# Hi and lo responsibilities gathered into the same columns, and bias rows multiplied with 128 rows

### What does this kernel compute?

```python
# block 1: x + L0(groupnorm(x)); three rounds of expectation-maximisation with K = 32 bases
x = einsum('oc,bchw->bohw', conv1_w, x) + conv1_b
m = mu
for _ in range(3):
    z = softmax(matmul(x_t, m), axis=2)          # 1024 pixels x 32 responsibilities
    z_ = z / (EPS + z.sum(axis=1, keepdims=True))
    m = _l2norm(matmul(xf, z_), axis=1)          # the gather
rec = relu(matmul(m, z.transpose(0, 2, 1)))
out = batchnorm(einsum('oc,bchw->bohw', conv2_w, rec))
# block 2: x + L1(groupnorm(x)); all are 1x1 convolutions
g_x, theta_x, phi_x = conv(g_w, g_b), conv(theta_w, theta_b), conv(phi_w, phi_b)
y = matmul(matmul(theta_x, phi_x) / N, g_x)
z = batchnorm(conv(w_w, w_b)(y)) + x
```

### What does the change do?

The hi image is multiplied by hi and by lo responsibilities in two matmuls of 32 columns that add into the same 32 columns of PSUM, instead of one of 64 columns. `mean_v` then has no two sums to add: it divides once, copies the quotient to fp16 and subtracts. The bias matmul takes 128 rows, of which those past row 63 are zero.

```diff
-        brow = sb("brow", [64, 2 * C], F16)
+        brow = sb("brow", [P, 2 * C], F16)
...
-        vsum_ps, vf_ps, m_ps = (ps[:, 0, a:a + CT * K2].rearrange("p (c k) -> p c k", c=CT) for a in (128, 256, 384))
-        v_ps = ps[:, 1, 0:2 * CT * K2].rearrange("p (c i q k) -> p c i q k", c=CT, i=PAIR, q=2)
+        vf_ps, m_ps = (ps[:, 0, a:a + CT * K2].rearrange("p (c k) -> p c k", c=CT) for a in (128, 256))
+        v_ps = ps[:, 1, 0:CT * K2].rearrange("p (c i k) -> p c i k", c=CT, i=PAIR)
...
-                nc.vector.tensor_scalar(brow[:, :], browf[0:64, :], S_W, None, ALU.mult).then_inc(vec_w.sem, 1)
+                nc.vector.tensor_scalar(brow[:, :], browf[:, :], S_W, None, ALU.mult).then_inc(vec_w.sem, 1)
...
                 dve.wait_ge(*pe_em(e, f"v{r}"))
-                nc.vector.tensor_reduce(vsum_ps.rearrange("p c (i k) -> p (c i) k", i=PAIR),
-                                        v_ps.rearrange("p c i q k -> p (c i) k q"), AX_X, ALU.add).then_inc(vec_em.sem, 1)
-                dve.wait_ge(*vec_em(e, f"vsum{r}"))
-                per_mass = imass[:, :].unsqueeze(1).to_broadcast([P, CT, K2])
-                nc.vector.tensor_tensor(vh[:, :, :], vsum_ps, per_mass, ALU.mult).then_inc(vec_em.sem, 1)
-                nc.vector.tensor_tensor(vf_ps, vsum_ps, per_mass, ALU.mult).then_inc(vec_em.sem, 1)
+                nc.vector.tensor_tensor(vf_ps, v_ps.rearrange("p c i k -> p c (i k)"),
+                                        imass[:, :].unsqueeze(1).to_broadcast([P, CT, K2]), ALU.mult).then_inc(vec_em.sem, 1)
                 dve.wait_ge(*vec_em(e, f"v{r}"))
+                nc.vector.tensor_copy(vh[:, :, :], vf_ps).then_inc(vec_em.sem, 1)
+                dve.wait_ge(*vec_em(e, f"vhi{r}"))
                 nc.vector.tensor_tensor(vl[:, :, :], vf_ps, vh[:, :, :], ALU.subtract).then_inc(vec_em.sem, 1)
...
-                            last = nc.tensor.matmul(v_ps[:, ct, i, :, :], xth[:, CT * i + ct, tile, :],
-                                                    zz[:, i, tile, 0:2, :], start=False, stop=tile == NT - 1,
-                                                    skip_group_check=True)
+                            for q in range(2):
+                                last = nc.tensor.matmul(v_ps[:, ct, i, :], xth[:, CT * i + ct, tile, :],
+                                                        zz[:, i, tile, q, :], start=False,
+                                                        stop=tile == NT - 1 and q == 1, skip_group_check=True)
...
-                nc.tensor.matmul(ps[:, 4 + j % 2, :], sixteens[0:64, :], brow[:, :], start=True, stop=False,
+                nc.tensor.matmul(ps[:, 4 + j % 2, :], sixteens[:, :], brow[:, :], start=True, stop=False,
```

More of the change, by code:

```diff
@@ L235, in base_names @@
         def base_names(r):
-            return [n + str(r) for n in ("mass", "imass", "ratio", "vsum", "vhi", "v", "vlo", "u0", "u1", "sq", "ny", "nyy",
+            return [n + str(r) for n in ("mass", "imass", "ratio", "v", "vhi", "vlo", "u0", "u1", "sq", "ny", "nyy",
                                          "norm", "den", "iden", "mhi", "m", "mlo")]
@@ L1277, in gather @@
                         for ct in range(CT):
-                            nc.tensor.matmul(v_ps[:, ct, i, 0, :], xtl[:, CT * i + ct, tile, :], zz[:, i, tile, 0, :],
+                            nc.tensor.matmul(v_ps[:, ct, i, :], xtl[:, CT * i + ct, tile, :], zz[:, i, tile, 0, :],
                                              start=i == tile == ct == 0, stop=False, skip_group_check=True)
```

### What did one profiled run look like?

One profiled execution on the slowest core, in us unless ns is written; L12 is line 12 of the kernel. 1 busy time (PEld: TensorE's weight loads), 2 busy tenths in 40 slices (PEclk: granted clock), 3 DMA queues, 4 the chain that ended last, 5 costly groups with the idle time before them and its releaser, 6 DMA issues. The chain is left out here.

```text
span 669.5 us, 17825 instructions
## 1 busy us (share of the span) xinstructions
PE 543.5 (81%) x7434; PEld 369.2 (55%) x7434; DVE 518.8 (77%) x1393; ACT 372.9 (56%) x564; POOL 158.3 (24%) x99
## 2 busy tenths in 40 slices
PE   0254657588999899989998899889997998899886
PEld 0143545355576566656765666666665675444543
DVE  5657759867889887988799888889898888867532
ACT  4414626563686567854885388637774524455242
POOL 0600400151205220430235021602061200221120
PEclk9996658788999899998999999999999899999889
DMA  6660190174018700790049204940293004201012
GB/s 261 89 227 1 26 275 18 64 128 188 2 32 185 259 2 3 199 295 13 2 159 242 106 2 142 192 174 2 59 204 119 2 6 154 95 32 64 32 63 95
DMA packets 80240, 70.53 MB, mean 105 GB/s; under 512 B 67616, under 2 KB 67616, under 8 KB 80032
## 3 DMA queue, kind: packets, MB, share of 16 engines
q1 hardware_dynamic: 80160, 69.39, 37.0%
HBM read 35.83 MB, written 16.78 MB: 79 GB/s over the span
## 5 line engine op out<-in xcount | busy, mean ns | idle before, releaser
L410 POOL TENSOR_TENSOR x_l<-x,x_h 128x1024 f16<-128x1024 f32 x32 | 68.9, 2154 | 86.1 <-ACT x_h L537 84.8
L428 POOL TENSOR_TENSOR x_l<-xs,x_h 128x1024 f16<-128x1024 f32 (+1 forms) x32 | 69.0, 2171 | 77.3 <-ACT x_h L524 77.3
L529 ACT ACTIVATE x<-x,gshift,gscale 128x1024 f32<-128x1024 f32 x32 | 39.5, 1234 | 57.4 <-DVE gshift L863 57.4
L999 DVE SCALAR_TENSOR_TENSOR pg_l<-ps,pg_h 128x512 f16<-128x512 f32 x64 | 43.7, 683 | 34.2 <-ACT pg_h L477 34.1
L477 ACT ACTIVATE pg_h<-ps 128x512 f16<-128x512 f32 x64 | 37.7, 595 | 52.6 <-PE ps L1234 52.6
L1228 PE MATMUL ps<-wpg_h,x_h 128*128 128x256 f16 x256 | 63.0, 284 | 0.0
L1228 PE MATMUL ps<-wpg_l,x_h 128*128 128x256 f16 x256 | 62.3, 282 | 0.0
L1228 PE MATMUL ps<-x_h,a_h 128*128 128x512 f16 x128 | 49.1, 384 | 6.0 <-DVE a_h L1022 5.9
L404 POOL TENSOR_TENSOR rstd<-gv,minus_half 128x2 f32<-128x2 f32 x16 | 11.2, 698 | 170.8 <-DVE gv L827 170.8
L1228 PE MATMUL ps<-mp_h,x_h 128*128 128x32 f16 x768 | 42.0, 178 | 10.2 <-ACT x_h L524 8.9
L1228 PE MATMUL ps<-rec_h,w2t_h 128*128 128x512 f16 x128 | 49.1, 384 | 0.9 <-DVE x L991 0.6
(11 more groups left out here) (229 smaller groups left out, 1506.2 us busy)
## 6 DMA issues: line engine op xcount, KB each, us to landing
image<-x_dram SPq DMA_DIRECT2D x16, 1024.0 KB, 7.4
xres<-x_dram SPq DMA_DIRECT2D x16, 1024.0 KB, 6.7
out_dram<-pack SPq DMA_DIRECT2D x16, 512.0 KB, 6.2
out_dram<-ob SPq DMA_DIRECT2D x16, 512.0 KB, 4.3
pack<-pack_dram SPq DMA_DIRECT2D x1, 1280.0 KB, 12.0
pack<-pack_dram SPq DMA_DIRECT2D x1, 939.0 KB, 5.3
xt_h<-x_h SPq DMA_TRANSPOSE x16, 5.1
xt_l<-x_l SPq DMA_TRANSPOSE x16, 5.1
```

The lines of the kernel that those rows point to most:

```text
L410: nc.gpsimd.tensor_tensor(x1l[:, i, ct, :], x1[:, i, ct, :], x1h[:, i, ct, :], ALU.subtract).then_inc(pool_gn2.sem, 1)
L428: nc.gpsimd.tensor_tensor(xl[:, k, 0:n], xs[:, k, 0:n], xh[:, k, 0:n], ALU.subtract).then_inc(pool_gn1.sem, 1)
L529: nc.scalar.activation(x1[:, i, ct, :], x1[:, i, ct, :], ACT.Identity, bias=gshift2[:, ct:ct + 1], scale=gscale2[:, ct:ct + 1]).then_inc(a ...
L999: nc.vector.scalar_tensor_tensor(pl[:, 2 * j:2 * j + 2, :].rearrange("p t c -> p (t c)"), ps[:, 4 + j % 2, :], S_PHI / (S_XN * S_W), ph[:, ...
```

### How fast was the old version?

| what | before |
| --- | --- |
| time, median of 3 runs (lowest, highest) | 668.57 us (668.47, 670.22) |
| the profiled execution's own time | 671.44 us |
| its span in the profile | 669.5 us |
| TensorE matmuls, busy | 543.5 us (81%), 7434 instructions |
| weight loads, busy | 369.2 us (55%), 7434 instructions |
| VectorE, busy | 518.8 us (77%) |
| ScalarE, busy | 372.9 us (56%) |
| 380 to 450 us: TensorE, VectorE busy, granted clock | 64.14 us, 60.58 us, 1.00 |
| 35 to 100 us: TensorE, VectorE busy, granted clock | 35.42 us, 42.07 us, 0.71 |
| 309.30 to 311.00 us, a hi gather of 32 matmuls: granted clock | 0.50 |

### Did it help?

Change in run time: -0.33%.

| what | before | after |
| --- | --- | --- |
| time, median of 22 runs each (lowest, highest) | 669.96 us (668.21, 672.17) | 667.94 us (665.43, 671.07) |
| ratio, 95% interval | | 0.9967 (0.9953 to 0.9982) |
| the profiled execution's own time, its span | 671.44 us, 669.5 us | 668.72 us, 666.9 us |

A forecast was written before the change was run, and what follows sets the result against it. The prediction took TensorE to bound the kernel in the full pipeline. Gather +12 us, bias matmul -11 us and VectorE -3 us summed to -2 us: 666.5 us, between 660 and 673.

The forecast's parts named there:

- The case called likeliest: Whole kernel: faster by over 0.3%, chance 0.46, against 0.33 for within 0.3% and 0.21 for slower.
- The gather was forecast to add 12 us: TensorE, hi gather: 64 narrow matmuls last 0.7 us more, in 17 gathers; about seven at clock 0.50 cost nothing.
- The bias matmul was forecast to give back 11 us: TensorE: 128 rows save 0.2 us at each of 64 bias matmuls, 12.8 us, 11 counted as some follow waits.
- the first one: Full pipeline: TensorE, busy for 64.14 of 70 us, bounds the kernel, so changes in its program order mostly show.
- VectorE's part: mean_v: v_h about 0.2 us earlier per round, some 0.3 us of VectorE freed, 24 times; 3 of 5 to 7 us counted.
- The way to slower: Gathers at full clock: narrow matmuls lower the clock, about 0.8 us in each of ten, 675 us; slower had chance 0.21.
- the sum of -2 us: Whole kernel: 12 for the gather, minus 11 for the bias matmul, minus 3 for VectorE, giving 666.5 us.

### Why was the prediction right in its sum and not in its terms?

The main cause of the measured 0.33% is that two changes of TensorE's work nearly cancel and VectorE's shorter step tips the balance. With the bias matmul on 128 rows and nothing else changed the kernel took 663.96 us against 670.48 us (ratio 0.9902); with the rest of the change and the old bias rows it took 674.64 us (ratio 1.0061). The two ratios multiply to 0.9962, and the change measured 0.9967 (0.9953 to 0.9982). With both changes of TensorE's work but VectorE's step as before, the kernel was 2.5 us slower (ratio 1.0037). The case called likeliest, faster by over 0.3%, is only just met: the interval reaches from 0.18% to 0.47%.

**The gather was forecast to add 12 us**, 0.7 us in each of 17 gathers at full clock. On TensorE that is nearly what happened: in the traces the hi gathers take 29.1 us in all before and 39.9 us after, from the start of each to the next matmul with idle time taken off, and those at a granted clock of 0.50 went only from 1.70 to 1.74 us. A matmul of 32 columns with its own weights takes 25 ns (64 in 1.60 us), one of 64 columns 29 ns (32 in 0.93 us), so half the columns save almost nothing. The Trainium skill, "TensorE: Matmul & The Clock Gate", section "Back-to-back issue gap", says so: from 1 to 64 columns a matmul takes about 60 cycles, an issue floor of about 25 ns. The trace agrees at 32 columns, with 25.0 ns; at 64 it has 29 ns.

What the kernel paid for it was not one number. The split of the gather alone cost 5.2 us (ratio 1.0077); put on top of the 128 bias rows and the short `mean_v` it costs 13 us (667.94 us with all three parts, ratio 0.9967; ratio 0.9777 without the split). In a slot (three rounds of one pair, 70.13 us before at full clock) it costs 1.42 us alone and 1.69 us on top of the others (70.69 against 69.00 us), close to one another; the rest of the difference lies outside such slots.

**The bias matmul was forecast to give back 11 us** of 64 times 0.2 us. The kernel got 6.5 us with the bias rows alone and 6.3 us with them on top of the rest of the change (0.9967/1.0061 = 0.9907). On TensorE the term was sized well: the next matmul follows after 0.21 us instead of 0.32 us, the gap ahead closed too, and with the bias rows alone TensorE was busy for 11.4 us less (532.1 against 543.5 us). The Trainium skill, "TensorEngine Tiling (Array Packing)", section "Key Properties", states that changing the tiling mode drains TensorE. The trace fits this: before, the weight load of 64 rows starts 0.12 us after the last matmul ahead of it, and the next load of 128 rows 0.31 us after the bias matmul, where with 128 rows throughout each load starts within 0.01 us of the matmul ahead of it. What TensorE does in these gaps no run shows.

The step that failed is the first one, that what changes in TensorE's program order mostly shows in the time, and with it the size of the bias term. With the bias rows alone, a slot at full clock freed 1.45 us of TensorE and became 0.49 us shorter; the other 0.96 us came back as waits for other engines. Four waits grew by 0.2 us each, as much as one bias matmul gives back: that for VectorE's new bases `m` from 0.4 to 0.6 us, and those for ScalarE's responsibilities `zz` from 0.2 to 0.4, its output tile `pack` from 0.2 to 0.4 and its sums of squares (`junk`) from 0.3 to 0.5 us. In the changed kernel they are as long, within 0.1 us. Only behind the last gather did the gain pass whole: 3.9 us with the bias rows alone, of which the 16 bias matmuls there make 3.2. A busy share of 64 of 70 us was read as "bounded by TensorE", but the 6 us of waits end on other engines and grow when TensorE arrives sooner. For added work the step did hold: the split alone kept TensorE busy for 1.51 us more in such a slot, which became 1.42 us longer, with the four waits as before.

**VectorE's part was forecast at 3 us** of 5 to 7. Alone, with the lo product left out of the mean, it gave 3.3 us (ratio 0.9951); taken out of the change it cost 4.7 us (ratio 1.0037 without it). Here one size was off: the copy was put at half of the 0.43 us sum and takes 0.29 us, so that v_h is about 0.1 us earlier, not 0.2 us.

**The way to slower, a lower clock from the long run of narrow matmuls, did not come.** In the profiled executions seven of the 24 hi gathers before took 1.7 us, their length at a granted clock of 0.50, and after the change again seven took that long (1.71 to 1.74 us, the others about 1.60); with the split alone just one stretch between about 166 us and the last gather is below full clock, against four before.

That the sum of -2 us held is luck. The bias term was forecast 4.5 us too large as a gain (11 against 6.5 us), and gather and VectorE together 4.9 us too large as a cost (12 - 3 = 9 us against the 4.1 us of ratio 1.0061); the two errors have opposite signs.

**What stays open** is in part why the terms do not multiply. In a slot at full clock they add: 0.49 us for the bias rows, 0.64 us for the short `mean_v`, 1.13 us for both. In the whole kernel bias rows and short `mean_v` give 0.9902 and 0.9951 alone, 0.9853 multiplied, and 0.9777 measured together, 5 us more. In the profiled executions, one of each kernel, 3.7 us fail to add. Of these, 1.9 us lie between about 166 us and the last gather, in stretches at a lower clock: against the same stretches at full clock (17.88, 21.62 and 30.63 us a slot before) this part is 3.5 us longer before, 4.3 us with the bias rows, 4.2 us with the short `mean_v`, and 3.0 us with both. The other 1.8 us lie ahead of 166 us, and none behind the last gather. In the same way the split alone adds 8.2 us to that middle part at full clock, of which 5.3 us are left in its execution, as there the lower clock takes 0.7 us instead of 3.5 us. Where the lower clock falls thus decides over 2 to 3 us; no run shows what makes it fall there, nor how far it is the same in each execution.

The 2.2 us that the changed kernel gains ahead of the second slot are not all shown to be the change's either. Three rounds with v_h 0.13 us earlier make 0.4 us of them. The four fp32 matmuls of `usq` in the second round took 0.91 us up to the next matmul before, at a granted clock of 0.50, and 0.50 us after, at 1.00: there too the lower clock fell elsewhere. The mean granted clock of a run does not order the times of one kernel (bias rows with short `mean_v`: 655.7 us at 0.943, 658.0 us at 0.964). It cannot be relied on for the start: in the execution at 0.964 the hi gathers at 38 and 58 us took 1.7 us, their length at 0.50, where the profile gives 1.00.

### What carries over to other kernels?

Price a change of a busy engine twice: by what its rows lose, and by the stretch between two fixed points of the pipeline, at one clock; here 1.45 us off TensorE was 0.49 us off the slot. A matmul of 64 rows among matmuls of 128 rows is worth padding with zeros, here 6.5 us for 64 of them. Cutting matmuls with their own weights from 64 columns to 32 to spare VectorE a sum did not pay here: both together cost 4.1 us. Test the parts of a bundle apart: here the same bundle without the split gather ran at 0.9777 instead of 0.9967 (with one product left out of the mean, so it is a bound and not a version).

### What was not expected of the hardware?

- A matmul of 64 rows between matmuls of 128 rows costs about 0.1 us ahead and 0.1 us behind, though its own duration (399 ns) is that of one with 128 rows (397 ns with the bias rows alone).
- At a granted clock of 0.50, 64 matmuls of 32 columns take 1.74 us and 32 of 64 columns 1.70 us; at full clock 1.60 and 0.93 us. The narrow ones hardly gain from the clock (1.74 against 1.60 us).
- A copy of 128 columns from fp32 in PSUM to fp16 takes 0.29 us, as long as the product of two operands over the same columns.
